# Turning normed tokens in halves and blocks: when the parts of a spread are signalled in a four-layer transformer kernel

## The chip, the cores and the metric

The kernel runs on all 8 cores of one Trainium2 chip. Each core executes the same program on its own share and never waits for another. The time is the device time of the slowest core, in microseconds (us).

## The reference

Four transformer layers in float32 are applied to `x` of shape (2, 1024, 256), with 16 heads of width 16. Around the attentions the layers differ in their modulation, but every token stage begins with the same step, a layer norm with optional scale and shift:

```python
def _ln(x):
    m = jnp.mean(x, axis=-1, keepdims=True)
    v = jnp.mean((x - m) ** 2, axis=-1, keepdims=True)
    return (x - m) / jnp.sqrt(v + EPS)
...
x_norm = _ln(x) * (1 + scale[:, None]) + shift[:, None]
qkv = x_norm @ W_qkv + b_qkv          # attention, self or windowed, or cross to a context of 154
x = x + gate[:, None] * (attn @ W_proj + b_proj)
h = act(_ln(x) * (1 + s2) + sh2) @ W1 # some layers: gelu or silu-gated, width 1024
x = x + gate2 * (h @ W2 + b2)
```

Layer 0 has self attention, cross attention and a gelu MLP; layer 1 windowed attention, cross attention over the 16 best keys and a gated MLP; layer 2 one cross attention; layer 3 self attention, cross attention and a gelu MLP.

## The kernel before

Four cores share a batch entry, and each core computes 256 of its 1024 tokens to the end. The earlier layers need all tokens, so stages 0 to 5 work on 1024 tokens and stages 6 and 7 on 256. Eight **token stages** alternate with seven attentions. A token stage is a list of phases for each chunk of tokens: projection of the attention's output (`proj`), residual and statistics, norm (`residual`, or `norm` in stage 0), **spread**, and then either the products for queries, keys and values (`q`, `qkv`) or the MLP (`up`, `down`), after which residual, norm, spread and the products for the next attention follow. Stages 2, 4 and 7 have an MLP; stages 2 and 4 therefore have two spreads for each chunk. Stages 0 to 5 have two chunks of four tiles of 128 tokens, stages 6 and 7 one chunk of two tiles.

`TokenOrder` writes the items of a stage down in one order for all engines: the second chunk runs one phase behind the first. For stage 1 that is proj of chunk 0, residual of chunk 0, proj of chunk 1, spread of chunk 0, residual of chunk 1, q of chunk 0, spread of chunk 1, q of chunk 1. Every engine walks that list in order, and semaphores written by hand join them.

A spread turns normed tokens (tokens on partitions) into features on partitions, which the following product needs:

- VectorE (`dve_token`, line 925) subtracts the mean and multiplies with the reciprocal deviation, tile by tile, into `xn`. The deviation comes from GpSimd by halves of a chunk (`rstd_ready`, line 654). After the last tile it raises `xn_ready`.
- TensorE (`pe_token`, `spread`, line 694) waits for `xn_ready` and for the copies of the spread before (`xt_ready`), and transposes each tile for each of KT = 2 blocks of 128 features into two PSUM banks, one for each block. After the last transpose it raises `spread_full`.
- ScalarE (`act_token`, `spread`, line 795 with scale and shift, line 798 without) waits for `spread_full` and copies each bank into `xt`, with one increment of `xt_ready` for each.
- TensorE's next product (line 754 in `up`, 766 in `q` and `qkv`) waits for the first copy before its first matmul and for the second copy before its second.

VectorE writes `xn[n % 2]`, and waits until the spread two before has been turned. Line 730 is the product of `proj` and `down`, line 905 the residual addition.

Of the kernel before, what the change touches and what calls it, by code (L numbers as in the profile page):

```python
# [26 lines left out]
P = 128  # L27
# [4 lines left out]
KT = D // P  # L32
# [249 lines left out]
def build_program(nc, ins, out):  # L282
# [3 lines left out]
    with ctx:  # L286
# [18 lines left out]
        ident = sb("ident", [P, P])  # L305
# [55 lines left out]
        xn = [w.rearrange("p (t d) -> p t d", t=4) for w in carve(xn_words, 4 * D, 4 * D)]  # L361
# [54 lines left out]
        ps = ctx.enter_context(nc.psum_tensor("ps", [P, 8, 512], F32))  # L416
        LIN = (0, 1, 2, 3)
        PS_SPREAD, PS_PAIR = 4, 6
# [19 lines left out]
        spread_full = sem("spread_full")  # L438
        xn_ready, xt_ready, h_ready, h_done = (sem(n) for n in ("xn_ready", "xt_ready", "h_ready", "h_done"))
# [55 lines left out]
        for s in range(STAGES):  # L495
            at, buf = 0, weights[s % 2]
            for name in weight_list(s):
                _, rows, cols = ins[name].shape
# [123 lines left out]
        def half_tiles(it, half):  # L622

            n = it["nt"] // 2
            return slice(n * half, n * half + n)
# [21 lines left out]
        def pool_token(pool, s):  # L647
            for it in order.stages[s]:
                if "ln" in it:
                    n = it["ln"]  # L650
                    for half in range(2):
                        cols = half_tiles(it, half)
                        pool.wait_ge(var_ready, 2 * n + half + 1)
                        nc.gpsimd.tensor_tensor(rstd[n % 2][:, cols], var_eps[n % 2][:, cols], minus_half[:, cols], ALU.pow)\  # L654
                            .then_inc(rstd_ready, 1)
                    if s == 0 and n == 0:
                        pool_constants(pool)
                    if s == 0 and n == 1:
                        pool.wait_ge(ctx_var_ready, 1)
                        for e in range(2):  # L660
                            nc.gpsimd.tensor_tensor(ctx_rstd[:, e, :], ctx_eps[:, e, :], minus_half[:, 0:2], ALU.pow).then_inc(ctx_rstd_ready, 1)
                if it["kind"] == "up":
                    pool.wait_ge(xn_ready, it["normed"])
                    for t in range(it["t0"], it["t0"] + it["nt"]):
                        pool_add_bias(pool, s, 1, t)
                if it["kind"] in ("q", "qkv") and it is not late_split(s):
                    for m in range(len(it["tiles"])):
                        pool_split(pool, it, m)
# [11 lines left out]
        def pe_token(pe, s, attention_tail):  # L680
# [5 lines left out]
            tail_beside = s and wide(ATTENTION[s - 1])  # L686
            def spread(it):
                n = it["lnt"]
                pe.wait_ge(xn_ready, n + 1)
                if n:  # L690
                    pe.wait_ge(xt_ready, KT * n)
                for k in range(KT):
                    for t in range(it["nt"]):
                        last = nc.tensor.transpose(ps[:, PS_SPREAD + k, t * P:(t + 1) * P],  # L694
                                                   xn[n % 2][:, t, k * P:(k + 1) * P], ident[:, :])
                last.then_inc(spread_full, 1)

            def early_spread(n_item):
                if spread_early(s, n_item + 1):
# [2 lines left out]
            for n_item, it in enumerate(order.stages[s]):  # L702
# [11 lines left out]
                if kind in ("proj", "down"):  # L714
# [7 lines left out]
                    for t in range(nt):  # L722
                        half, at = divmod(t, nt // 2)
# [59 lines left out]
        def act_token(act, s):  # L783
            def spread(it):
                n = it["xt"]
                act.wait_ge(spread_full, it["lnt"] + 1)
                if n >= 2:

                    what, count = order.xt_last_product[n - 2]
                    act.wait_ge(lin_full if what == "lin" else pair_full, count)  # L790
                _, scale, shift = it["spec"][1]
                for k in range(KT):
                    src = ps[:, PS_SPREAD + k, 0:it["w"]]
                    if scale:
                        nc.scalar.activation(xt[n % 2][:, k, 0:it["w"]], src, ACT.Identity, bias=mod_col(shift, k),  # L795
                                             scale=mod_col(scale, k)).then_inc(xt_ready, 1)
                    else:
                        nc.scalar.activation(xt[n % 2][:, k, 0:it["w"]], src, ACT.Copy).then_inc(xt_ready, 1)
# [70 lines left out]
        def dve_token(dve, s, link, beside=None):  # L869
# [11 lines left out]
            for n_item, it in enumerate(order.stages[s]):  # L881
# [27 lines left out]
                if kind in ("residual", "norm"):  # L909
                    if "store" in it:  # L910
                        dve.drain().then_inc(x_final, 1)
                    else:
                        n = it["ln"]
                        if kind == "norm":
                            dve.wait_ge(x_loaded[t0 // nt], 16)
                            for half in range(2):
                                statistics(it, n, it["spec"][1][0], half)
                        if beside and n_item == 0:
                            beside(0)
                        if n >= 2:  # L920
                            dve.wait_ge(spread_full, n - 1)
                        for t in range(nt):
                            if t % (nt // 2) == 0:
                                dve.wait_ge(rstd_ready, 2 * n + t // (nt // 2) + 1)
                            last = nc.vector.tensor_scalar(xn[n % 2][:, t, :], x[:, t0 + t, :], mv[n % 2][:, t, 0:1], rstd[n % 2][:, t:t + 1],
                                                           ALU.subtract, ALU.mult)
                        last.then_inc(xn_ready, 1)
                if kind in ("q", "qkv") and it is not late_split(s):
                    dve_split(dve, it, link)
                if beside:  # L930
# [258 lines left out]
        def ln_uses(s):  # L1189
            return max(it["ln"] + 1 for st in order.stages[:s + 1] for it in st if "ln" in it)  # L1190
# [11 lines left out]
        def pool_gating(pool, s, piece):  # L1202

            pool.wait_ge(branch_loaded, 16 * branch_rows[s + 1])
            if piece[0] != "x" and s == 1:
                pool.wait_ge(first_gate_ready, 1)
            if piece[0] != "x" and s > 1:
                it = order.stages[s - 1][-1]
                for n in range(it["lin"], it["lin"] + len(it["gates"])):
                    pool.wait_ge(lin_free[n % 4], n // 4 + 1)  # L1210
            if piece[0] == "bias":
                i = piece[1]
                nc.gpsimd.tensor_tensor(branch_bias[:, i, :], branch_bias[:, i, :], branch_gate[:, i, :], ALU.mult).then_inc(bias_gated, 1)
            if piece[0] == "weights":
                _, i, wname, k = piece
                pool.wait_ge(w_loaded[s % 2], 16 * weight_count[s])
                w = weight_at[wname][:, k, :]
                nc.gpsimd.tensor_tensor(w, w, branch_gate[:, i, :], ALU.mult).then_inc(weights_gated, 1)
            if piece[0] == "x":
                pool.wait_ge(xn_ready, ln_uses(s - 1))  # L1220
                pool_add_bias(pool, s, 0, piece[1])

        def pool_add_bias(pool, s, i, t):
# [1114 lines left out]
```

## Time and profile before

| | |
|---|---|
| median of 3 runs | 1054.1 us |
| the runs | 1053.27, 1111.24, 1054.1 us |
| the profiled execution | 1047.18 us |
| its span, slowest core | 1045.0 us |
| spans of the other cores | 1033.8 to 1042.2 us |
| TensorE, VectorE, ScalarE, GpSimd busy | 84%, 62%, 51%, 25% of the span |

The span runs from the first to the last instruction of a core. "Busy" for TensorE counts matmuls whose ends are modelled, so a high share is not a share of its peak. One of the three timed runs is an outlier that the median leaves aside.

### The profile page before, as it was taken

To read this page: it belongs to the slowest core of one execution; us is meant where nothing else is said; L and a number is where in the kernel's file an instruction comes from. 1 tells how busy PE (TensorE), PEld (TensorE's weight loads), DVE (VectorE), ACT (ScalarE), POOL (GpSimd) and SP (SyncE) were. 2 spreads that over 40 slices of the span, in tenths; PEclk is the share of its full clock that TensorE was granted. 3 is DMA by queue.
4 is the path that set the end of the run, shared out by engine and by line. 5 is a ranking of instruction groups with operands and counts; after the bars stand their busy time and mean duration, and the time that the engine had idled before them with its cause. 6 is when DMAs were issued, how large, how long until landed. Compare 5 with 4: busy or idle time off the path is not lost.

```text
span 1045.0 us, 15803 instructions; the slowest of 8 cores (1033.8 to 1045.0 us)
## 1 busy us (share of the span) xinstructions
PE 882.4 (84%) x5152; PEld 442.1 (42%) x5152; DVE 651.9 (62%) x1916; ACT 531.8 (51%) x942; POOL 260.1 (25%) x324
## 2 busy tenths in 40 slices
PE   3889999999888889987778778789998898799577
PEld 1542222222242346655544444454646235333335
DVE  5987888888076541164479999954224665684231
ACT  2534666666834642153747888852113465257242
POOL 4513803500021430042025335633001121110021
PEclk9887999999997999995995656669999699789668
DMA  8556102000026300067033510000002310740110
GB/s 253 155 135 171 26 16 87 16 1 1 1 77 184 95 1 1 3 190 165 18 90 94 155 57 2 1 2 0 1 0 68 110 51 14 184 131 1 44 33 11
DMA packets 42232, 69.12 MB, mean 66 GB/s; under 512 B 10398, under 2 KB 30630, under 8 KB 41382
## 3 DMA queue, kind: packets, MB, share of 16 engines
q1 hardware_dynamic: 41530, 67.95, 23.6%
q8 instruction: 42, 0.69, 0.3%
q14 instruction: 40, 0.33, 0.1%
q10 hardware_dynamic: 620, 0.15, 0.1%
HBM read 51.54 MB, written 14.61 MB: 63 GB/s over the span
## 4 chain that ended last, share of the span: by engine, by line
PE 49%; DVE 25%; issue 10%; ACT 6%; DMA 4%; SPq 3%; POOL 2%; ACTq 0%; DVEq 0%; POOLq 0%
PE ps L754 9%; PE ps L730 8%; PE ps L1319 6%; DVE work L1873 6%; PE ps L1393 5%; DVE work L1876 3%; PE ps L1431 3%; PE ps L766 3%; PE ps L1354 2%; ACT work L1737 2%; DVE work L1952 2%; DVE work L1958 2%; PE ps L1324 2%; PE ps L1565 2%; SPq L1088 1%
## 5 line engine op out<-in xcount | busy, mean ns | idle before, releaser
L1737 ACT ACTIVATE work<-ps 128x1024 f32<-128x1024 f32 (+1 forms) x232 | 220.8, 983 | 156.1 <-PE ps L1354 55.9
L1873 DVE TENSOR_REDUCE work<-ps 128x1 f32<-128x512 f32 x320 | 206.9, 686 | 43.6 <-PE ps L1319 40.7
L1319 PE MATMUL ps<-work 96*128 96x512 bf16 x320 | 122.0, 417 | 12.1 <-DVE work L1873 7.8
L654 POOL TENSOR_TENSOR work<-work,minus_half 128x2 f32<-128x2 f32 (+1 forms) x36 | 27.2, 758 | 412.9 <-DVE work L879 412.9
L754 PE MATMUL ps<-work,weights 128*128 128x512 f32 (+1 forms) x224 | 93.2, 578 | 2.7 <-ACT work L795 2.7
L1876 DVE TENSOR_REDUCE work<-ps 128x2 f32<-128x308 f32 x144 | 62.5, 475 | 43.8 <-PE ps L1324 41.6
L905 DVE TENSOR_TENSOR x<-x,ps 128x512 f32<-128x512 f32 (+1 forms) x34 | 21.7, 638 | 96.9 <-PE ps L730 96.5
L1319 PEld LDWEIGHTS ps<-work 96*128 96x128 bf16 x320 | 28.5, 99 | 119.0 <-DVE work L1873 106.2
L1285 POOL TENSOR_TENSOR work<-work 128x308 f32<-128x308 f32 x64 | 53.6, 837 | 80.3 <-ACT work L1790 71.9
L766 PE MATMUL ps<-work,weights 128*128 128x512 f32 (+1 forms) x144 | 65.1, 604 | 9.6 <-ACT work L795 7.3
L1846 DVE RECIPROCAL work<-ps 128x16 f32<-128x16 f32 (+1 forms) x48 | 11.8, 245 | 98.3 <-PE ps L1565 98.3
L1354 PE MATMUL ps<-work 98*128 98x512 bf16 x256 | 70.3, 391 | 3.0 <-ACT work L1737 2.8
L1393 PE MATMUL ps<-work,v_ones 128*32 128x512 f32 x512 | 69.5, 614 | 0.4 <-ACT work L1737 0.4
L730 PE MATMUL ps<-weights,work 128*128 128x256 f32 x288 | 63.5, 381 | 2.5 <-ACTq L836 1.4
L754 PEld LDWEIGHTS ps<-work,weights 128*128 128x128 f32 x224 | 44.3, 199 | 49.1 <-issue 46.7
L645 POOL TENSOR_TENSOR work<-work 128x512 bf16<-128x512 f32 (+1 forms) x36 | 46.5, 1292 | 74.0 <-DVE work L867 74.0
L1324 PE MATMUL ps<-work 96*128 96x154 bf16 (+1 forms) x288 | 44.9, 268 | 18.0 <-DVE work L1876 5.6
L730 PEld LDWEIGHTS ps<-weights,work 128*128 128x128 f32 x288 | 54.3, 190 | 12.2 <-ACTq L836 2.8
L795 ACT ACTIVATE work<-ps,mod 128x512 f32<-128x512 f32 (+1 forms) x30 | 21.3, 762 | 74.9 <-PE ps L694 74.9
L1613 PE MATMUL ps<-work 96*128 96x154 bf16 x128 | 25.2, 296 | 34.0 <-ACT work L1781 33.8
L1781 ACT ACTIVATE work<-ps,work 128x154 f32<-128x154 f32 x128 | 42.6, 384 | 21.2 <-DVE work L1958 20.9
L1699 ACT ACTIVATE o_t<-ps,small 64x256 f32<-64x256 f32 (+1 forms) x96 | 43.2, 450 | 19.4 <-PE ps L1573 18.0
(142 smaller groups left out, 1567.1 us busy)
## 6 DMA issues: line engine op xcount, KB each, us to landing
q_parts<-work SPq DMA_DIRECT2D x20, 384.0 KB, 2.7
work<-q_parts SPq DMA_DIRECT2D x37, 192.0 KB, 3.4
work<-q_parts SPq DMA_DIRECT2D x37, 128.0 KB, 3.3
k_parts<-work SPq DMA_DIRECT2D x12, 384.0 KB, 3.1
work<-k_parts SPq DMA_DIRECT2D x24, 192.0 KB, 3.8
work<-k_parts SPq DMA_DIRECT2D x24, 128.0 KB, 3.6
work<-q_parts SPq DMA_DIRECT2D x37, 64.0 KB, 3.2
weights<-in_L_xcond_w_ada SPq DMA_DIRECT2D x1, 2304.0 KB, 11.8
```

The source lines that it names most:

```text
L645: nc.gpsimd.tensor_tensor(third, rest, second, ALU.subtract).then_inc(lo_ready, 1)
L730: last = nc.tensor.matmul(ps[:, n % 4, at * D:(at + 1) * D], src, w[:, k, :], start=(k == 0), stop=(k == ks - 1))
L754: last = nc.tensor.matmul(ps[:, n % 4, 0:W], w[:, k, mm * P:(mm + 1) * P], xt[it["xt"] % 2][:, k, 0:W], start=(k == 0), stop=(k == KT - 1))
L766: last = nc.tensor.matmul(ps[:, n % 4, 0:wq], w[:, k, col:col + P], xt[it["xt"] % 2][:, k, 0:wq], start=(k == 0), stop=(k == KT - 1))
L1285: nc.gpsimd.tensor_tensor(tk_prob(k % 2), tk_exp(k % 2), tk_rest[k % 2], ALU.subtract).then_inc(prob_ready, 1)
L1319: last = nc.tensor.matmul(dst, qs[0:R_PAIRS, j, t * P:(t + 1) * P], k_cols(a, u, R_PAIRS, j, kh * CW, CW), start=True, stop=True)
L1324: last = nc.tensor.matmul(dst[:, b * S:(b + 1) * S], qs[0:R_MAX, j, t * P:(t + 1) * P], k_cols(a, u, R_MAX, j, 0, S), start=True, stop=True)
L1354: last = nc.tensor.matmul(dst, k_cols(a, u, R_ALL, j, kt * P, P), qs[0:R_ALL, j, :], start=True, stop=True)
L1393: last = nc.tensor.matmul(out_bank[32 * j:32 * j + 32, :], v_ones[:, kt, u * HG + j, :], pr[:, j % 2 * CW:(j % 2 + 1) * CW], start=(kt == ...
L1737: nc.scalar.activation(dst, src, ACT.Exp, scale=SCALE).then_inc(exp_done, 1)
L1873: ins_ = nc.vector.tensor_reduce(rows_max[:, j, t, kh:kh + 1], src, AX.X, ALU.max)
L1876: ins_ = nc.vector.tensor_reduce(negs[:, jp * 2:jp * 2 + 2, t], src[:, 0:2 * S].rearrange("p (a s) -> p a s", a=2), AX.X, ALU.max, negate= ...
```

## The change

Three signals of a spread are cut finer, and each waiter waits for what it reads. VectorE raises `xn_ready` after each half of a chunk's tiles. TensorE transposes half 0 for both blocks of features, waits for half 1, transposes its tiles for block 0, raises `spread_full`, then for block 1, and raises it again. Before it writes a bank it waits only for the copy out of that bank. ScalarE waits for its block before each copy. All other waits on these semaphores count two for one.

```diff
@@ pool_token and the biases of a stage @@
-                    pool.wait_ge(xn_ready, it["normed"])
+                    pool.wait_ge(xn_ready, 2 * it["normed"])
...
@@ pe_token @@
             def spread(it):
                 n = it["lnt"]
-                pe.wait_ge(xn_ready, n + 1)
-                if n:
-                    pe.wait_ge(xt_ready, KT * n)
-                for k in range(KT):
-                    for t in range(it["nt"]):
-                        last = nc.tensor.transpose(ps[:, PS_SPREAD + k, t * P:(t + 1) * P],
-                                                   xn[n % 2][:, t, k * P:(k + 1) * P], ident[:, :])
-                last.then_inc(spread_full, 1)
+                for half in range(2):
+                    pe.wait_ge(xn_ready, 2 * n + half + 1)
+                    for k in range(KT):
+                        if half == 0 and n:
+                            pe.wait_ge(xt_ready, KT * (n - 1) + k + 1)
+                        cols = half_tiles(it, half)
+                        for t in range(cols.start, cols.stop):
+                            last = nc.tensor.transpose(ps[:, PS_SPREAD + k, t * P:(t + 1) * P],
+                                                       xn[n % 2][:, t, k * P:(k + 1) * P], ident[:, :])
+                        if half:
+                            last.then_inc(spread_full, 1)
...
@@ act_token @@
             def spread(it):
                 n = it["xt"]
-                act.wait_ge(spread_full, it["lnt"] + 1)
                 if n >= 2:
                     what, count = order.xt_last_product[n - 2]
                     act.wait_ge(lin_full if what == "lin" else pair_full, count)
                 _, scale, shift = it["spec"][1]
                 for k in range(KT):
+                    act.wait_ge(spread_full, KT * it["lnt"] + k + 1)
...
@@ dve_token @@
                         if n >= 2:
-                            dve.wait_ge(spread_full, n - 1)
+                            dve.wait_ge(spread_full, KT * (n - 1))
                         for t in range(nt):
...
-                        last.then_inc(xn_ready, 1)
+                            if t % (nt // 2) == nt // 2 - 1:
+                                last.then_inc(xn_ready, 1)
```

TensorE's queue in stage 4, from the projection of chunk 1 over the first spread of chunk 0 to the up product, before (`ident,work` are the transposes; the names in brackets are the semaphores waited for):

```order
L730 MATMUL ps<-weights,o_t 128x256 [waits lin_free3,lin_free2,o_ready]
L730 MATMUL ps<-weights,o_t 128x256 x7
L694 MATMUL ps<-ident,work 128x128 [waits xt_ready,xn_ready]
L694 MATMUL ps<-ident,work 128x128 x7
L754 MATMUL ps<-work,weights 128x512 [waits xt_ready,lin_free0]
L754 MATMUL ps<-work,weights 128x512 [waits xt_ready]
```

The same piece after, where line 730 is 733, 694 is 696 and 754 is 757:

```order
L733 MATMUL ps<-weights,o_t 128x256 [waits lin_free3,lin_free2,o_ready]
L733 MATMUL ps<-weights,o_t 128x256 x7
L696 MATMUL ps<-ident,work 128x128 [waits xt_ready,xn_ready]
L696 MATMUL ps<-ident,work 128x128
L696 MATMUL ps<-ident,work 128x128 [waits xt_ready]
L696 MATMUL ps<-ident,work 128x128
L696 MATMUL ps<-ident,work 128x128 [waits xn_ready]
L696 MATMUL ps<-ident,work 128x128 x3
L757 MATMUL ps<-work,weights 128x512 [waits xt_ready,lin_free0]
L757 MATMUL ps<-work,weights 128x512 [waits xt_ready]
```

The eight transposes stand where they stood, but are cut into 2, 2 and 4 by waits, with the second wait for the norm in the middle. Which tile and block each turns has changed order: half 0 for both blocks comes first.

ScalarE's queue at the same spread, between the last copy of the attention's output and the activation's table load, before:

```order
L1699 ACTIVATE o_t<-ps,small 64x2x128 [waits norm_t_full]
L1699 ACTIVATE o_t<-ps,small 64x2x128
L795 ACTIVATE work<-ps,mod 128x512 [waits lin_full,spread_full]
L795 ACTIVATE work<-ps,mod 128x512
```

And after, where line 795 is 798:

```order
L1703 ACTIVATE o_t<-ps,small 64x2x128 [waits norm_t_full]
L1703 ACTIVATE o_t<-ps,small 64x2x128
L798 ACTIVATE work<-ps,mod 128x512 [waits spread_full,lin_full]
L798 ACTIVATE work<-ps,mod 128x512 [waits spread_full]
```

Nothing moved; the second copy has a wait of its own.

## Rows read from the trace of the kernel before

**Rows 1.** The list of cores: span and mean granted TensorE clock.

```profile
core 4: 1040.4 us, clock 0.867
core 5: 1045.0 us, clock 0.868
...
core 7: 1041.6 us, clock 0.875
```

**Rows 2.** The chain that ended last, from the page: shares by engine.

```profile
PE 49%; DVE 25%; issue 10%; ACT 6%; DMA 4%; SPq 3%; POOL 2%; ACTq 0%; DVEq 0%; POOLq 0%
```

**Rows 3.** Timeline, stage 1: start, us, engine line op operands xcount, idle before.

```profile
289.42 5.35 PE L730 MATMUL ps<-weights,o_t 128*128 128x256 f32 x24
...
293.22 0.73 DVE L925 TENSOR_SCALAR work<-x,work 128x256 f32<-128x256 f32 x2
...
294.23 0.74 DVE L925 TENSOR_SCALAR work<-x,work 128x256 f32<-128x256 f32 x2 [0.27 <-POOL work L654]
...
295.02 1.09 PE L694 MATMUL ps<-ident,work 128*128 128x128 f32 x8 [0.26 <-DVE work L925]
...
296.14 1.08 ACT L798 ACTIVATE work<-ps 128x512 f32<-128x512 f32 x2 [5.58 <-PE ps L694]
```

**Rows 4.** Timeline, the same transposes in stages 2 and 5.

```profile
380.90 1.10 PE L694 MATMUL ps<-ident,work 128*128 128x128 f32 x8 [0.25 <-DVE work L925]
...
879.48 1.09 PE L694 MATMUL ps<-ident,work 128*128 128x128 f32 x8 [0.25 <-DVE work L925]
```

**Rows 5.** The chain in order of time, stage 4: start, us, what.

```profile
708.39 1.10 PE ps L694 x8
...
709.52 0.79 ACT work L795
...
710.44 1.96 PE ps L754 x4
```

**Rows 6.** Timeline: stage 4's second product, and three exponentials in stage 0.

```profile
711.01 0.19 PEld L754 LDWEIGHTS ps<-work,weights 128*128 128x128 f32 x1 [0.31 <-ACT work L795]
...
282.73 2.98 ACT L1737 ACTIVATE work<-ps 128x1024 f32<-128x1024 f32 x3
```

**Rows 7.** Groups of ScalarE by shape: xcount, busy us and mean ns, idle before.

```profile
L1737 ACT ACTIVATE work<-ps 128x1024 f32<-128x1024 f32 x212 | 210.0, 1023 | 148.3 <-PE ps L1354 55.9 <-PE ps L1368 48.0 <-PE ps L1363 20.5
...
L795 ACT ACTIVATE work<-ps,mod 128x512 f32<-128x512 f32 x28 | 20.2, 776 | 68.0 <-PE ps L694 68.0
```

**Rows 8.** The chain, first spread after the MLP, stages 2 and 4.

```profile
435.91 4.53 PE ps L730 x21
440.44 0.89 PE ps L694 x8
...
795.75 0.89 PE ps L694 x8
```

**Rows 9.** Timeline, stages 6 and 7.

```profile
976.74 0.41 DVE L925 TENSOR_SCALAR work<-x,work 128x256 f32<-128x256 f32 x1
...
978.07 0.66 PE L694 MATMUL ps<-ident,work 128*128 128x128 f32 x4 [2.59 <-DVE work L925]
...
1022.55 0.72 PE L694 MATMUL ps<-ident,work 128*128 128x128 f32 x4 [2.58 <-DVE work L925]
```

**Rows 10.** Timeline, stage 3, transposes and copies of the second chunk.

```profile
535.48 1.04 PE L694 MATMUL ps<-ident,work 128*128 128x128 f32 x8
...
536.83 1.45 ACT L795 ACTIVATE work<-ps,mod 128x512 f32<-128x512 f32 x2
```

**Rows 11.** The chain (first row) and the timeline, stage 0.

```profile
18.04 0.02 DVEq L2184
...
18.21 1.45 ACT L795 ACTIVATE work<-ps,mod 128x512 f32<-128x512 f32 x2 [11.51 <-PE ps L694]
```

**Rows 12.** Two stretches of stage 7: busy (xcount) PE, PEld, DVE, ACT, POOL; then PEclk.

```profile
1024.00:1029.00 5.00, 4.99 (x12) 4.01 (x13) 0.00 (x0) 2.45 (x4) 0.00 (x0) 0.50 0.00 0
1035.00:1040.00 5.00, 5.00 (x25) 4.41 (x24) 0.42 (x1) 0.00 (x0) 0.00 (x0) 1.00 0.00 0
```

More of the change, by code:

```diff
@@ L1219, in pool_gating @@
             if piece[0] == "x":
-                pool.wait_ge(xn_ready, ln_uses(s - 1))
+                pool.wait_ge(xn_ready, 2 * ln_uses(s - 1))
                 pool_add_bias(pool, s, 0, piece[1])
```

## The prediction

> **What bounds the kernel now.** I read the list of cores first. The slowest core took 1045.0 us, and the cores' mean granted clocks lie between 0.867 and 0.875 [rows 1], so no die was held back. The profiled execution took 1047.18 us, which is 2.2 us around that span. The timed runs have a median of 1054.1 us, 0.7% above it. I work out a difference from the profiled execution and take it off 1054.1. Next came the chain of work that ended last: half of it is TensorE and a quarter VectorE [rows 2]. Each core works alone, so what shortens its chain shortens its time. Third, I read the timeline around every turning of normed tokens (a "spread"; line 694 is the transposes, 795 and 798 the copies). There are 18: two in stages 0, 1, 3 and 5, four in stages 2 and 4, one in stages 6 and 7. The question for each is whether its transposes and first copy lie on the chain, and what TensorE did just before.
>
> In stage 1, TensorE ends the projection of the second chunk at 289.42 + 5.35 = 294.77. VectorE has normed the first two token tiles at 293.95 and the last two at 294.97, after waiting for GpSimd in between. The eight transposes start at 295.02 and the copy at 296.14 [rows 3]. Stages 2 to 5 repeat this to 0.01 us: eight transposes in 1.09 or 1.10 us, TensorE idle 0.25 us before them and waiting for the norm (the first and the last of these four stand in [rows 4]). The chain passes through transposes, first copy and product; stage 4 shows it [rows 5].
>
> **The change part by part.** No compute instruction is added. Eight transposes of 1.09 us, of which one alone takes 0.27 us, start (1.09 - 0.27) / 7 = 0.117 us apart. The first copy was released after eight, and is now released after six, counted from when TensorE can begin.
>
> *First spread after a projection, stages 1 to 5.* Half 0 is ready at 293.95, but TensorE is busy until 294.77, so most of the overlap offered by the early signal can't be used: 0.25 us of it is. From 294.77 six transposes take 5 x 0.117 + 0.27 = 0.86 us, and end at 295.63. With the same 0.03 us of signal as now, the copy starts at 295.65 instead of 296.14: 0.49 us. Were half 0 wholly out of the way at 295.02 (the modelled end of the product can be late), the copy would start after two transposes, 0.39 us, and 0.70 us would be saved. Were nothing overlapped, the two transposes that leave the path would still save 0.23. I take 0.49, since the product's end is a row. Five times: **2.45 us** (1.2 to 3.5).
>
> *First spread after an MLP, stages 2 and 4.* TensorE comes straight from the down product of the second chunk, the norm is long done, and the chain runs from that product into the transposes without a gap [rows 8]. Only the two transposes leave: 2 x 0.117 x 2 = **0.47 us**.
>
> *Stages 6 and 7.* They have one chunk of two tiles, and a half is one tile. TensorE is idle for 2.6 us before the transposes, and the first tile is normed at 976.74 + 0.41 = 977.15, so half 0 is turned well before 978.07. The first copy then waits for one transpose of 0.27 us instead of four in 0.66 and 0.72 us [rows 9]: 0.39 + 0.45 = **0.84 us** (0.26 if only one transpose leaves each).
>
> *Second-chunk spreads and stage 0: nothing.* In stage 3 the second chunk's transposes end at 536.52, but the copy starts at 536.83, held by the copies of the first chunk's queries that are ahead of it on ScalarE [rows 10]. Stages 1 and 4 end in the same order. In stages 0 and 5 this spread stands ahead of the value product, and in stages 2 and 4 its transposes in the MLP stand ahead of the first chunk's down product, so the copy has cover either way. The cover is that product; without it each would be worth the 0.23 above. In stage 0 the transposes start at 16.15 and would start earlier, but the first copy waits for the modulation, which VectorE signals at 18.04, against a copy at 18.21 now [rows 11]; and the chain there runs over VectorE, not over the transposes. At most 0.1 us.
>
> *The new waits.* ScalarE's second copy gets a wait of its own. It is satisfied when it comes, since the last two transposes take 0.23 us and the first copy 0.78. But it may cost the overlap of the two copies. They now take 1.45 us at 0.776 each [rows 3, 7, 11], an overlap of 0.10. Three exponentials in a row, each of which has a wait that is already satisfied, take 2.98 us at 1.023 each [rows 6, 7], an overlap of (3 x 1.023 - 2.98) / 2 = 0.045. The difference, 0.06 us, lies on the path, since the second product waits 0.31 us for the second copy [rows 6]. Nine path spreads: **-0.5 us** (0 to -0.9 if all overlap is lost). Behind that wait on ScalarE stand the activations or query copies, and they wait for the product of this copy anyway. TensorE's wait for half 1 has only the rest of the spread and the next product behind it, and they need it anyway. VectorE and GpSimd only wait for doubled counts. SyncE's queue isn't touched.
>
> The signal on the transposes can be charged from a page. Here the copy starts 0.02 to 0.03 us after the last transpose, with one signal for each spread; the change makes it two. The Trainium skill, page "TensorE: Matmul & The Clock Gate", section "The cost: per-tile semaphore tail", fits 26.3 ns of tail for every further increment; by that rule nine more on the path would take an estimated 0.2 us from the gain, and the sum would be 3.1 us instead of 3.3. No row of this trace shows two signals that close on TensorE.
>
> The **sum**: 2.45 + 0.47 + 0.84 - 0.5 = 3.3 us, or 0.3%. Bounds: 1.2 + 0.47 + 0.26 - 0.9 = 1.0 us and 3.5 + 0.47 + 0.84 + 0.1 = 4.9 us. I expect it to arrive at the end whole, because after each of these products the chain goes on through copies, DMAs and products that begin when they are fed. The profiled execution would be 1047.18 - 3.3 = 1043.9, the median **1050.8 us**. About 2% (21 us) is what a measurement of this kernel can tell from no change, so the forecast is "no difference of that size".
>
> **The rivals.**
> *A. The overlap doesn't come, or is eaten.* Each split costs what it saves: the waits break the pipelining of the transposes (one more start of 0.27 instead of 0.117 us, 0.15 us a spread, 1.4 us for nine), and all the copies' overlap is lost, 0.9 us. Then 2.45 + 0.47 + 0.84 - 2.3 = 1.5 us is left at most, and 0.5 if stages 1 to 5 save just 0.3 each: 1052.6 to 1053.6, say 1053.3 us. For it speaks that half 0 meets a busy TensorE in five of nine places; against it, that stages 6 and 7 have an idle one.
> *B. The clock gives more.* In stage 7, after idle time before the spread, the granted clock is 0.50, which is 1.2 GHz, and 12 matmuls start in 5 us; at 1.00, which is 2.4 GHz, 25 of the same width start [rows 12]. In those 5 us that costs 2.6 us (13 of 25 matmuls not done). The cores' means spread from 0.867 to 0.875 [rows 1], so 0.868 on the slowest can move by about 0.008. TensorE holds 49% of the chain, 512 us, and 512 x 0.008 / 0.868 = 4.7 us. Less idle time ahead of products could turn the clock that way: 1050.8 - 4.7 = 1046.1 us.
> *C. The clock takes it back: slower than before.* The same mechanism with the other sign. Everything behind each spread moves to another moment, and a long product that now runs at 1.00, as the end of stage 7 does, meets a stretch at 0.50 as its beginning does, 2.6 us each [rows 12]. It decides once two more appear than disappear: 5.2 - 3.3 = 1.9 us slower, 1056.0 us. Against it speaks that the change makes idle time shorter and not longer.
> *D. It doesn't do what it says.* If TensorE issued in another order than written, or the signals fired together at the end, nothing would move: 1054.1 us. The program's order shows the wait between the halves, so I count it within A.
>
> **How the numbers follow.** The forecast's own case (1.0 to 4.9 us less) has 0.58; A 0.15; B 0.13; C 0.10; something larger, over 2%, 0.02 to either side, by a state of the clock or of DMAs that no row shows. The range has to take in B and C and some difference between runs of one program, since the profiled one and the median already lie 7 us apart: 1042 to 1057 us leaves out less than 2 in 10. The likeliest case's own range is 1049.2 to 1053.1. Faster by over 2%: 0.02; within 2%: 0.96; slower: 0.02.
>
> **What the changed profile would show.** In stages 1 to 5 the transposes start with no idle time behind the projection, a quarter of a microsecond earlier, and take longer in all; the first copy starts before the last transposes end, some 0.65 us after the second half is normed instead of 1.14 to 1.17. In stages 6 and 7 half of the transposes stand 0.9 us before the rest, and the first copy starts 0.3 us after the second norm. The pair of copies takes 1.50 rather than 1.45 us. The second-chunk copies stay where they are against the copies ahead of them. I would be wrong if the granted clock in the long products (stages 2, 4 and 7) differed from now, or if the chain after the spread ran over something that isn't fed by it, such as a load or a signal that keeps its time.

## The result, and the profile after

The changed kernel has a median of 1051.7 us in 21 runs, the kernel before one of 1055.84 us in as many. The ratio is 0.9962, with a 95% interval of 0.9949 to 0.9976: the change takes 0.0038 x 1055.84 = 4.0 us off, 0.24% to 0.51%. A ratio compares only the runs in the faster of two states of the chip's clock, while a median is over all runs. The forecast of 1050.8 us on a base of 1054.1 was a ratio of 0.9969. The profiled execution of the changed kernel took 1048.97 us, 1.8 us more than the one before it, and the list of cores says why that is no measure of the change. Columns: span, mean granted clock; first the two dies (cores 0 to 3 and 4 to 7) before, then the changed kernel.

```profile
die 0 (median of its cores): 1039.6 us, clock 0.871
die 1 (median of its cores): 1041.0 us, clock 0.869
```

```profile
core 4: 1046.8 us, clock 0.863
...
die 0 (median of its cores): 1036.2 us, clock 0.866
die 1 (median of its cores): 1045.0 us, clock 0.859
```

The median span of cores 0 to 3 fell from 1039.6 to 1036.2 us, that of cores 4 to 7 rose from 1041.0 to 1045.0 at a lower clock. The loss sits in the long products of the MLPs. From the first transpose of stage 4 to that of stage 5, cores 4 to 7 took 174.2 to 175.8 us and cores 0 to 3 took 169.4 to 170.9; before, all eight took 170.2 to 171.2. In one stretch of stage 4's up product, core 4 was granted 0.93 and did 72 matmuls in 31 us (columns as in [rows 12]):

```profile
708.00:739.00 31.00, 30.75 (x72) 13.78 (x72) 10.40 (x22) 7.59 (x12) 7.06 (x10) 0.93 0.00 0
```

Core 0 was granted 1.00 in the same stretch of the same execution, and did 83. (The counts compare roughly, since a core that is further on has other products in this stretch: before, at 1.00, core 5 did 81 and core 0 did 99.)

```profile
708.00:739.00 31.00, 30.08 (x83) 14.19 (x82) 11.98 (x26) 8.90 (x12) 7.05 (x10) 1.00 0.00 0
```

So the spans of two profiled executions can't show 4 us. What can is the interval from the end of the last norm to the start of the first copy, which in stages 1 to 5 has the same length on all eight cores, to 0.01 us. Stage 1 after, in the timeline:

```profile
287.69 5.34 PE L733 MATMUL ps<-weights,o_t 128*128 128x256 f32 x24
...
291.50 0.74 DVE L928 TENSOR_SCALAR work<-x,work 128x256 f32<-128x256 f32 x2
...
292.50 0.74 DVE L928 TENSOR_SCALAR work<-x,work 128x256 f32<-128x256 f32 x2 [0.26 <-POOL work L654]
...
292.88 1.07 PE L696 MATMUL ps<-ident,work 128*128 128x128 f32 x8
...
293.82 1.08 ACT L801 ACTIVATE work<-ps 128x512 f32<-128x512 f32 x2 [4.98 <-PE ps L696]
```

Against [rows 3]: the second half is normed at 293.24, and the copy starts at 293.82, 0.58 us behind it; before, those were 294.97 and 296.14, 1.17 us apart. (From the trace's unrounded times it is 0.59 and 1.18 to 1.19.) The transposes start at 292.88, 0.15 us before the modelled end of the projection and 0.36 before the end of the norm (before: 0.05 behind it). They take 1.07 us, 0.02 less than before, and the copy no longer waits for the last two. Stages 2 to 5 are the same to 0.01 us, where [rows 4] had 0.25 us of idle time; stage 5:

```profile
882.15 1.07 PE L696 MATMUL ps<-ident,work 128*128 128x128 f32 x8
...
883.10 1.45 ACT L798 ACTIVATE work<-ps,mod 128x512 f32<-128x512 f32 x2 [4.99 <-PE ps L696]
```

The chain in order of time at stage 4, against [rows 5], runs from the projection into six transposes, and the view no longer has it wait for the norm:

```profile
706.54 0.71 PE ps L696 x6
707.25 0.02 issue
707.27 0.02 ACTq L795
707.28 0.05 issue
707.33 0.79 ACT work L798
708.12 0.14 issue
708.25 2.81 PE ps L757 x6
```

(Blocks outside, below, shows that the norm is a limit at nearly the same moment.) The shares on the page are no measure of this. TensorE's went from 49% [rows 2] to 55%, but 6% of the span is over 60 us, and the second profile of the same changed kernel has 51%:

```profile
PE 55%; DVE 24%; issue 9%; ACT 6%; DMA 3%; SPq 1%; POOL 1%; ACTq 0%; DVEq 0%; POOLq 0%
```

Stage 6, against [rows 9]: two transposes stand ahead of the second norm, two behind it, and the copy starts 0.49 us behind that norm's end. In both stages three of the eight cores show 0.48 or 0.49 us, the other five, whose transposes take longer, 0.63.

```profile
979.17 0.44 PE L696 MATMUL ps<-ident,work 128*128 128x128 f32 x2 [1.72 <-DVE work L928]
979.57 0.41 DVE L928 TENSOR_SCALAR work<-x,work 128x256 f32<-128x256 f32 x1 [0.45 <-POOL work L654]
...
980.04 0.44 PE L696 MATMUL ps<-ident,work 128*128 128x128 f32 x2 [0.43 <-DVE work L928]
980.47 0.66 ACT L801 ACTIVATE work<-ps 128x256 f32<-128x256 f32 x2 [6.67 <-PE ps L696]
```

In stage 3 the second chunk's copies still start behind the query copies that are ahead of them on ScalarE, as in [rows 10]:

```profile
533.82 1.06 PE L696 MATMUL ps<-ident,work 128*128 128x128 f32 x8
...
534.60 0.68 ACT L851 ACTIVATE work<-ps,small 128x512 bf16<-128x512 f32 x1
...
535.17 1.45 ACT L798 ACTIVATE work<-ps,mod 128x512 f32<-128x512 f32 x2
```

In stage 0 the transposes start at 16.31, take 1.94 us in all, and again end before the copy at 19.10, which waits for the modulation [rows 11].

One more thing changed that is easy to miss in the diff. In the old code ScalarE waited for `spread_full` first and then for the product that still reads `xt`; in the new code the `spread_full` wait stands inside the loop, behind the other. Of the first copy's two waits, the one written second is an instruction of its own in the trace. Before, that was the wait of line 790, for the old product, and it was done early: it starts at 289.6 in stage 1, where the copy starts at 296.14.

```profile
L790 ACTq EVENT_SEMAPHORE  x16: 17/17/17, 289.6 to 1015.6; - x16
```

After, it is line 795, the wait for the signal itself, and it sits on the chain above with 0.02 us of its own and 0.05 of issue behind it:

```profile
L795 ACTq EVENT_SEMAPHORE  x17: 17/17/1196, 17.9 to 1025.0; - x17
```

From the end of the transposes to the copy there were 0.03 us before ([rows 5]: 708.39 + 1.10 to 709.52), and there are 0.08 in stage 4 after (706.54 + 0.71 to 707.33). From the unrounded times it is 0.04 us before and 0.10 after, on all cores and in all kernels below: 0.06 us more a spread.

### The profile page after: what moved, and what is told of

Read it like the earlier page. It is cut to its first block, busy times and chain, and to the rows that moved or that the text cites. A ratio compares the mean times of both kernels' runs of the same rounds, so it can differ in the third digit from the quotient of the medians.

```text
span 1046.8 us, 15803 instructions; the slowest of 8 cores (1033.2 to 1046.8 us)
## 1 busy us (share of the span) xinstructions
PE 893.3 (85%) x5152; PEld 448.0 (43%) x5152; DVE 649.5 (62%) x1916; ACT 531.3 (51%) x942; POOL 259.9 (25%) x324
## 4 chain that ended last, share of the span: by engine, by line
PE 55%; DVE 24%; issue 9%; ACT 6%; DMA 3%; SPq 1%; POOL 1%; ACTq 0%; DVEq 0%; POOLq 0%
PE ps L733 10%; PE ps L757 9%; DVE work L1877 7%; PE ps L1323 6%; PE ps L769 6%; PE ps L1397 5%; DVE work L1880 3%; PE ps L1435 3%; PE ps L778 2%; PE ps L1358 2%; ACT work L1741 2%; DVE work L1956 2%; DVE work L1962 2%; PE ps L1569 2%; DMA work<-work 2%
## 5 line engine op out<-in xcount | busy, mean ns | idle before, releaser
L757 PE MATMUL ps<-work,weights 128*128 128x512 f32 (+1 forms) x224 | 99.6, 610 | 2.3 <-ACT work L798 2.3
L769 PE MATMUL ps<-work,weights 128*128 128x512 f32 (+1 forms) x144 | 69.2, 635 | 9.3 <-ACT work L798 7.4
L733 PE MATMUL ps<-weights,work 128*128 128x256 f32 x288 | 67.2, 397 | 2.5 <-ACTq L839 1.4
L757 PEld LDWEIGHTS ps<-work,weights 128*128 128x128 f32 x224 | 46.6, 209 | 52.8 <-issue 50.5
L733 PEld LDWEIGHTS ps<-weights,work 128*128 128x128 f32 x288 | 56.9, 199 | 13.2 <-ACTq L839 2.8
```

What stands on the lines that cost most here:

```text
L733: last = nc.tensor.matmul(ps[:, n % 4, at * D:(at + 1) * D], src, w[:, k, :], start=(k == 0), stop=(k == ks - 1))
L757: last = nc.tensor.matmul(ps[:, n % 4, 0:W], w[:, k, mm * P:(mm + 1) * P], xt[it["xt"] % 2][:, k, 0:W], start=(k == 0), stop=(k == KT - 1))
L769: last = nc.tensor.matmul(ps[:, n % 4, 0:wq], w[:, k, col:col + P], xt[it["xt"] % 2][:, k, 0:wq], start=(k == 0), stop=(k == KT - 1))
```

## The experiments

Each kernel is given as its edit to the changed kernel. "Wait" is from the end of the last norm to the first copy in stages 1 to 5; "after the MLP" is from the first transpose to the first copy. Before, they are 1.19 and 1.07 us, in the change 0.59 and 0.92 (up to 1.06 on cores with a lower granted clock there). The values are equal on all eight cores unless a sentence says otherwise.

### Halves alone

```diff
                         if half == 0 and n:
-                            pe.wait_ge(xt_ready, KT * (n - 1) + k + 1)
+                            pe.wait_ge(xt_ready, KT * n)
...
-                        if half:
-                            last.then_inc(spread_full, 1)
+                last.then_inc(spread_full, KT)
```

> TensorE turns by halves as in the change, but signals once, after the last transpose. In the trace of the change the eight transposes of stages 1 to 5 start 0.36 us before the second half is normed (before: 0.06 after it) and end 0.71 us after it. Theory 1 (both cuts save, and add up): the first copy then starts 0.74 us after the second norm, against 1.19 before and 0.59 in the change, 0.45 us gained five times; nothing at the first spread after an MLP; 0.2 to 0.5 us in stages 6 and 7. Sum 2.3 to 3.0 us, ratio to the kernel before 0.9972 to 0.9978. Theory 2 (only the signal by blocks carries the gain, the early half just waits elsewhere): copy at 1.1 us or later, ratio 1.000.

1060.67 us (12 runs) beside 1060.69 (35 runs) of the kernel before, which stand beside the next three kernels too; ratio 0.9948, interval 0.9884 to 1.0013. That can't tell 2 us. In the trace the wait is 0.81 us: the transposes start as in the change, and the copy comes behind the eighth. (On six cores it is 1.70 us in stage 5, of which more under the change once more.)

```profile
293.57 0.73 DVE L927 TENSOR_SCALAR work<-x,work 128x256 f32<-128x256 f32 x2 [0.27 <-POOL work L654]
...
293.95 1.07 PE L696 MATMUL ps<-ident,work 128*128 128x128 f32 x8
...
295.12 1.08 ACT L800 ACTIVATE work<-ps 128x512 f32<-128x512 f32 x2 [5.20 <-PE ps L696]
```

The early start alone gives 1.19 - 0.81 = 0.38 us a spread, as the first theory has it. The 0.07 us that it comes later than the expected 0.74 is the longer step to ScalarE: 0.10 us in the rows (293.95 + 1.07 to 295.12), where 0.03 was counted. After the MLP it costs: 1.13 us instead of 1.07.

### Blocks alone

```diff
-                for half in range(2):
-                    pe.wait_ge(xn_ready, 2 * n + half + 1)
-                    for k in range(KT):
...
-                        if half:
-                            last.then_inc(spread_full, 1)
+                pe.wait_ge(xn_ready, 2 * n + 2)
+                for k in range(KT):
+                    if n:
+                        pe.wait_ge(xt_ready, KT * (n - 1) + k + 1)
+                    for t in range(it["nt"]):
...
+                    last.then_inc(spread_full, 1)
```

> TensorE waits for both halves, turns block 0 of all tiles, signals, then block 1, signals. Theory 1: four transposes leave the path instead of two, since block 0 is done first: 4 x 0.109 = 0.44 us at each of seven spreads (stages 1 to 5, and after the MLPs of stages 2 and 4), and 0.2 us in stages 6 and 7: 3.5 us, ratio 0.9967; the first copy of stages 1 to 5 starts 0.75 us after the second norm. Theory 2 (most of the change's 4.0 us is the overlap with the norm of the second half): at most 1.5 us, ratio 0.9986.

1055.79 us (12 runs), ratio 0.9954, interval 0.9913 to 0.9994. TensorE is idle 0.25 us again, and the copy starts behind four transposes, 0.81 us after the norm (1.17 on two cores in stage 5):

```profile
293.13 0.73 DVE L925 TENSOR_SCALAR work<-x,work 128x256 f32<-128x256 f32 x2 [0.26 <-POOL work L654]
...
293.92 1.09 PE L694 MATMUL ps<-ident,work 128*128 128x128 f32 x8 [0.25 <-DVE work L925]
...
294.67 1.09 ACT L798 ACTIVATE work<-ps 128x512 f32<-128x512 f32 x2 [5.20 <-PE ps L694]
```

So this part gives 0.38 us as well, where 0.44 was expected, and again the 0.06 of ScalarE's step is missing. Together the parts give 0.59 and not 0.76. The next kernel shows why: with the early start, two transposes are left behind the norm, whether six or four stand ahead of the first signal. After the MLP the copy comes at 0.70 us: with no norm to wait for, the halves only stand in the way. The chain there (stage 2) has the same step as the change on ScalarE, though each signal here raises the semaphore by one and only once before the copy:

```profile
439.88 0.45 PE ps L694 x4
...
440.35 0.02 ACTq L792
...
440.42 0.79 ACT work L795
```

### Blocks outside, halves inside

```diff
-                for half in range(2):
-                    pe.wait_ge(xn_ready, 2 * n + half + 1)
-                    for k in range(KT):
-                        if half == 0 and n:
-                            pe.wait_ge(xt_ready, KT * (n - 1) + k + 1)
+                for k in range(KT):
+                    if n:
+                        pe.wait_ge(xt_ready, KT * (n - 1) + k + 1)
+                    for half in range(2):
+                        if k == 0:
+                            pe.wait_ge(xn_ready, 2 * n + half + 1)
...
-                        if half:
-                            last.then_inc(spread_full, 1)
+                    last.then_inc(spread_full, 1)
```

> Both signals, but block 0 of all tiles is turned first (half 0, half 1), then block 1. Theory 1 (in stages 1 to 5 TensorE, free only 0.16 to 0.2 us before the second norm, is the limit, so fewer transposes ahead of the first signal help): the first copy starts 0.45 us after the second norm instead of 0.59 in the change, 0.74 us earlier than before, five times; after the MLPs of stages 2 and 4 four transposes leave, 0.44 us each; stages 6 and 7 as in the change. Sum 3.7 + 0.9 + 0.7 = 5.3 us, ratio 0.9950, a microsecond under the change. Theory 2 (the second norm is the limit): copy at 0.59 us as in the change, ratio 0.996.

1053.77 us (12 runs), ratio 0.9909, interval 0.9862 to 0.9957. After the MLP the copy comes at 0.70 us, 0.22 less than in the change and 0.37 less than before, where 0.44 was expected. In stages 1 to 5 it stays at 0.59 (on two cores 1.17 in stage 5, of which more below), and the 0.45 expected fell. The rows say why: TensorE turns the two tiles of half 0 for block 0 and then stands still until the norm, since nothing else of this block is ready. Its third weight load comes 0.05 us after the norm has ended at 295.13.

```profile
294.40 0.73 DVE L928 TENSOR_SCALAR work<-x,work 128x256 f32<-128x256 f32 x2 [0.27 <-POOL work L654]
294.56 0.35 PEld L697 LDWEIGHTS ps<-ident,work 128*128 128x128 f32 x2
...
294.77 1.29 PE L697 MATMUL ps<-ident,work 128*128 128x128 f32 x8
...
295.18 0.64 PEld L697 LDWEIGHTS ps<-ident,work 128*128 128x128 f32 x6 [0.27 <-DVE work L928]
...
295.72 1.08 ACT L801 ACTIVATE work<-ps 128x512 f32<-128x512 f32 x2 [4.99 <-PE ps L697]
```

The change fills that time with half 0's block 1 and then has two transposes left, as this kernel has. The limit is the norm's end plus two transposes and the signal, and not the number of transposes ahead. In the change two limits nearly meet: its fifth transpose starts 0.08 us behind the norm, where it would stand without any wait, and here the third starts 0.06 behind it; the one after that starts 0.22 us behind the norm in both kernels. So the second theory holds.

### The change in second-chunk spreads only

```diff
+                if it["t0"] == 0:
+                    pe.wait_ge(xn_ready, 2 * n + 2)
+                    if n:
+                        pe.wait_ge(xt_ready, KT * n)
+                    for k in range(KT):
+                        for t in range(it["nt"]):
+                            last = nc.tensor.transpose(...)
+                    last.then_inc(spread_full, KT)
+                    return
```

> The change only in the spreads of second chunks; first chunks (and stages 6 and 7, which have only a first one) turn and signal as before. Theory 1 (second-chunk spreads have cover: their copies are held by other copies on ScalarE, or stand under products): ratio 1.000, less than 0.3 us. Theory 2 (they carry a share of the gain): 8 spreads by 0.2 to 0.6 us, ratio 0.996 to 0.998.

1059.9 us (12 runs), ratio 0.9968, interval 0.992 to 1.0015: not told by time. By the trace the wait is 1.25 us, 0.06 more than before, and the second-chunk copies stand this 0.06 later against their own chunk's norm, since they follow the first chunk's (1.47 for 1.42 us in stage 1, 1.66 for 1.60 in stage 3, 3.12 for 3.05 in stage 4).

```profile
293.96 0.74 DVE L938 TENSOR_SCALAR work<-x,work 128x256 f32<-128x256 f32 x2 [0.26 <-POOL work L654]
...
294.75 1.09 PE L695 MATMUL ps<-ident,work 128*128 128x128 f32 x8 [0.25 <-DVE work L938]
...
295.94 1.08 ACT L811 ACTIVATE work<-ps 128x512 f32<-128x512 f32 x2 [5.64 <-PE ps L695]
```

So the change gives nothing in second-chunk spreads, as expected. The 0.06 us was not expected, and it is here alone, with the transposes as before. Two things could cause it: the signal by two, or the order of ScalarE's waits, which all these kernels have from the change. Blocks alone signals by one and has the same step, so the size of the increment isn't needed for it; the order of the waits is common to all. No kernel changes that order alone.

### The change once more, beside two others

The unchanged text of the change, run again later beside the next two kernels.

> The changed kernel once more, beside the next two on one chip, since the first chip's intervals were wide. Every theory expects the first copies where the change's trace has them: 0.59 us after the second norm in stages 1 to 5, 0.92 us after the first transpose behind the MLPs, and a ratio to the kernel before of 0.996 within its interval.

1055.31 us (12 runs) beside 1059.23 (29 runs) of the kernel before; ratio 0.9995, interval 0.9955 to 1.0035. The wait is 0.59 us in stages 1 to 4 and 0.92 after the MLP, but in stage 5 it is 1.44 on all cores. Core 7:

```profile
876.85 6.48 PE L733 MATMUL ps<-weights,o_t 128*128 128x256 f32 x24
...
882.03 0.73 DVE L928 TENSOR_SCALAR work<-x,work 128x256 f32<-128x256 f32 x2 [0.27 <-POOL work L654]
...
883.15 1.23 PE L696 MATMUL ps<-ident,work 128*128 128x128 f32 x8
...
884.21 1.45 ACT L798 ACTIVATE work<-ps,mod 128x512 f32<-128x512 f32 x2 [6.20 <-PE ps L696]
```

The projection takes 6.48 us for 5.34, so it ends after the norm. The granted clock, last column but two, was 0.81 in this stretch:

```profile
870.00:880.00 10.00, 9.48 (x48) 6.18 (x49) 4.02 (x12) 3.12 (x7) 0.70 (x1) 0.81 0.02 4
```

From the first transpose of stage 4 to that of stage 5 these cores took 174.6 to 176.1 us, and those of the next kernel 169.0 to 170.3; from there to the end it was 171.3 to 172.1 against 161.5 to 164.9. The same program in the profile after has none of this stretch. Four of the profiles have it on some or all cores, and the one profile of the kernel before on none, but its timed runs have cores that look like it: of 280 core times in the first 35 runs, 160 had a mean clock of at least 0.86 and a mean span of 1041.5 us, and 86 had one of 0.838 to 0.856 (here it is 0.843 to 0.848) and 1054.8 us. So the stretch comes with the chip and not with the edit; what starts it stays open. It is why the intervals of times are wider than the effects.

### Blocks outside once more

The same text as two sections above.

> Block 0 of all tiles first, again. Its trace has the first copy 0.59 us after the second norm in stages 1 to 5, as the change has, and 0.22 us earlier than the change behind the MLPs of stages 2 and 4. By the trace it is worth 0.4 us over the change, ratio 0.9958 to the kernel before; the 0.9909 of the first chip would have to come again if there were more in it than that.

1054.36 us (13 runs), ratio 0.9947, interval 0.9899 to 0.9995. The wait is 0.59 us in all five stages and 0.70 after the MLP, and the cores' spans are 1031.1 to 1041.4 us. In the stretch of the 0.81 above (870 to 880), this kernel's slowest core was granted 1.00. The ratio of 0.9909 didn't come again, so nothing speaks for more in it than the trace shows.

### Blocks outside, a signal for each normed tile

```diff
-                for half in range(2):
-                    pe.wait_ge(xn_ready, 2 * n + half + 1)
-                    for k in range(KT):
-                        if half == 0 and n:
-                            pe.wait_ge(xt_ready, KT * (n - 1) + k + 1)
...
-                        if half:
-                            last.then_inc(spread_full, 1)
+                for k in range(KT):
+                    if n:
+                        pe.wait_ge(xt_ready, KT * (n - 1) + k + 1)
+                    for t in range(it["nt"]):
+                        if k == 0:
+                            pe.wait_ge(xn_ready, normed_before(n) + t + 1)
...
+                    last.then_inc(spread_full, 1)
...
-                            if t % (nt // 2) == nt // 2 - 1:
-                                last.then_inc(xn_ready, 1)
+                            last.then_inc(xn_ready, 1)
```

`normed_before(n)` is the number of tiles normed before spread `n`; GpSimd's two waits use it too.

> As the block-outer kernel, but VectorE signals each normed tile and TensorE waits for each in block 0. Theory 1 (since the block-outer kernel has TensorE standing still until the second half is normed, the norm's end is the limit, and then two transposes with the slow start after a wait, 0.164 us apart): only one transpose is left behind the last norm, the first copy of stages 1 to 5 starts 0.40 to 0.43 us after the last norm instead of 0.59, five times 0.17 us, 0.8 us in all under the block-outer kernel; nothing after the MLPs; stages 6 and 7 as they are. Ratio 0.995. Theory 2 (TensorE's work, not the norm, is the limit, or further signals cost what they save): 0.55 us or later.

1054.4 us (12 runs), ratio 0.9938, interval 0.988 to 0.9996. The wait is 0.48 us and after the MLP 0.70. Only one transpose is left behind the norm now:

```profile
292.75 0.73 DVE L930 TENSOR_SCALAR work<-x,work 128x256 f32<-128x256 f32 x2 [0.27 <-POOL work L654]
...
293.13 1.18 PE L699 MATMUL ps<-ident,work 128*128 128x128 f32 x8
...
293.96 1.08 ACT L803 ACTIVATE work<-ps 128x512 f32<-128x512 f32 x2 [4.87 <-PE ps L699]
```

The expected 0.40 to 0.43 us was 0.05 too early. A transpose that follows a wait lasts 0.33 us and not 0.27 (unrounded times), and this one is now the last ahead of the signal, so one transpose less behind the norm is worth 0.11 us and not 0.16. By the trace this kernel is 5 x 0.11 + 2 x 0.22 = 1.0 us better than the change. By time it isn't told from it: their intervals overlap.

### The spans of cores that kept their clock

Every timed run lists the span of each core, so there is a finer measure than the slowest core. I took the mean over all cores whose mean granted clock was at least 0.86 (my choice; no core of the profile before is below it).

| kernel | saved on the path by the trace, us | mean span, us (standard error, cores) |
|---|---|---|
| the kernel before | 0 | 1041.5 (0.28, 160), again 1041.5 (0.29, 162) |
| second chunk only | -9 x 0.06 = -0.5 | 1042.0 (0.45, 65) |
| halves alone | 5 x 0.38 - 2 x 0.06 + 0.3 = 2.1 | 1038.9 (0.54, 52) |
| blocks alone | 5 x 0.38 + 2 x 0.37 + 0.5 = 3.1 | 1038.1 (0.46, 66) |
| the change | 4.0 | 1037.7 (0.51, 85), again 1038.1 (0.52, 59) |
| blocks outside | 5 x 0.59 + 2 x 0.37 + 0.7 = 4.4 | 1036.6 (0.41, 67), again 1036.8 (0.36, 78) |
| signal for each tile | 5 x 0.71 + 2 x 0.37 + 0.7 = 5.0 | 1036.9 (0.43, 68) |

The last term of each sum is stages 6 and 7. The order is that of the trace up to the last two, but neighbours in the table are mostly not told apart. From second chunk only to the change the trace gives 4.5 us, the spans 4.3 and 3.9. Against the kernel before, in the runs made beside it, the change once more saves 3.4 us, blocks outside 4.9 and 4.7, a signal for each tile 4.6, and second chunk only loses 0.5. The first figure of the change, 1037.7, is the weakest: those runs have many cores with a clock just around the bound, and with a bound of 0.855 or 0.865 it would be 1039.2 or 1035.4, while its second figure stays within 1037.4 and 1038.2. The cores of one run aren't independent; one mean for each run gives errors of 0.2 to 0.6 us.

## Why the prediction was right, and where its steps were off

**The mechanism and the sum.** 3.3 us was predicted, within 1.0 to 4.9, and 4.0 measured, with an interval of 2.5 to 5.4. The mechanism is the predicted one: the first copies of nine spreads on the path come earlier, and the intervals add up to 5 x 0.59 + 2 x 0.16 + 0.58 + 0.15 = 4.0 us. That the two figures agree to 0.1 us is luck, for the interval is wide and the last two terms hang on the clock (below). The spans of the change once more give 3.4 us. So most of it arrived at the end, as predicted; that all of it did is finer than these times can tell.

**Stages 1 to 5: 0.49 predicted, 0.59 measured.** Several errors partly cancel. The transposes follow each other at 0.109 us and not 0.117 (0.117 is the mean with the first gap behind a wait, 0.164), and TensorE takes the first one 0.15 us before the modelled end of the product, which I took for a wall. Six then end 0.495 us after the norm and not 0.66; that alone would give 0.66 us. The step to ScalarE takes 0.10 us and not 0.04, which takes 0.06 back. The transposes start 0.41 us earlier against the norm, not 0.25, and take 1.07 us in all, not longer than the 1.09 before as forecast: they no longer begin behind a wait, and the wait in their middle costs 0.03 us. The bound of 0.70, for a projection wholly out of the way, held.

**After the MLP: 0.23 predicted, 0.16 measured.** Two transposes less are 0.22, and the same 0.06 goes off.

**Stages 6 and 7: 0.84 predicted, 0.73 measured** (medians over cores: 0.58 and 0.15). The size hangs on how fast a core's transposes are at that moment, since before the change from the first transpose to the copy it took 0.69 us on some cores and 1.15 on others: the copy came 0.75 us after the norm or 1.21. I took both stages from one core of one execution. The granted clock was 0.50 on core 4 in stage 6 (1.21 us) and 1.00 on core 5 in stage 7 (its transposes 0.109 us apart). Like with like, cores with the short transposes go from 0.75 to 0.48 and those with the long ones from 1.21 to 0.63, so a stage saves 0.27 or 0.58, and the whole sum is 3.8 to 4.4 us by the clock alone. With short transposes 0.39 and 0.45 were predicted, with the copy 0.3 us behind the second norm. It comes at 0.48, because the one transpose behind the wait lasts 0.33 us and the step to ScalarE 0.10.

**The waits: the step that failed.** "It may cost the overlap of the two copies", -0.5 us, named the wrong place. The pair of copies at the path spreads of stages 2 to 5 takes 1.45 us as before, in every kernel here: a wait that is already satisfied cost no overlap. Why the exponentials, from which I took 0.045 us of overlap, overlap less stays open. What did cost something lies ahead of the first copy, 0.06 us, and by the rows it is the other wait. I read the order of ScalarE's queue and saw "waits spread_full,lin_full" where "lin_full,spread_full" had stood, and wrote that nothing moved; one of the two is an instruction of its own, and the new code makes it the one on the path. Nine times 0.06 is 0.5 us, by coincidence the size of the term. That no other cause is left isn't shown: a kernel that only puts the two waits back in their old order wasn't run. By these rows I would estimate it 0.5 us faster than the change.

**Two signals for one.** In halves alone (one signal ahead of the copy, two counts at once) and in blocks alone (one signal ahead, one behind) the step from the last transpose counted to the copy is the same 0.10 us, and the pair of copies takes 1.45 us in both. By the Trainium skill, page "TensorE: Matmul & The Clock Gate", section "The cost: per-tile semaphore tail", each further increment adds 26.3 ns to the tail, and an estimated 0.2 us stood for it beside the sum. No run here shows that: the first copy never waits for the second signal.

**Second chunks and stage 0: nothing, right.** Second chunk only shows it for the second chunks. In stage 0 the first copy still waits for the modulation.

**The rivals.** A fell: the wait in the middle does break the pipelining, but by 0.03 us in stages 1 to 5 and 0.055 in stages 6 and 7, not by 0.15, and no overlap of the copies was lost. B and C were right that the clock moves by microseconds (13 us in the change once more), but no run shows that the edit moves it: the same text had it once and once not, and the kernel before has cores like it in its timed runs. D fell with the first row. The range of 1042 to 1057 held, but its width came from the clock and not from the costs.

## What to carry to other kernels

When a consumer waits for a group of results, ask for each waiter what it reads first, order the work so that this ends first, and signal it; then look at what the producer has still to deliver, since behind the last norm no order of transposes helps and only a finer signal does. When a loop is cut by new waits, look at which of two waits for one instruction now comes last: by these rows the one that arrives late belongs on the instruction and not ahead of it, which here would mean to write it first (argued, not run). For effects below half a per cent measure intervals in the trace, from one event to another on the same core, and the spans of cores that kept their clock.

## What the runs showed of the hardware

- Where two waits stood ahead of one ScalarE instruction, the one written second was a separate instruction. With the late one there, the chain shows 0.02 us for it and 0.05 of issue, and from transposes to copy it took 0.10 us instead of 0.04. That the order of the waits is the cause is argued.
- Transposes of 128x128 float32 last 0.27 us each and start 0.109 us apart. The first behind a wait lasts 0.33, and the next starts 0.164 behind it. At a granted clock of 0.50 (core 4 of the profile before, stage 6) they last 0.42 us and start 0.213 apart.
- TensorE began the next instruction up to 0.15 us before the modelled end of a chain of matmuls.
- A stretch of some 75 us (about 830 to 905) with a granted clock of 0.81 appeared on all cores in one profile and on two to six in three others. Cores of the kernel before with such a mean clock took 13 us longer. And the granted clock in the up products was 0.93 on cores 4 to 7 and 1.00 on cores 0 to 3 in one execution.
